# A four-layer graph attention kernel: heads' features on GpSimd, mask edges on VectorE, ten heads' denominators on ScalarE, another start

### What is the reference?

```python
# x: (16, 1024, 128) float32, adj: (1024, 1024) int32, about 3% ones
h = relu(layernorm(x)); x = x + L0(h, adj)   # masked attention, one head
h = relu(layernorm(x)); x = x + L1(h, adj)   # eight heads, below
h = relu(layernorm(x)); x = x + L2(h, adj)   # masked attention, one head, then elu
h = relu(layernorm(x)); x = x + L3(h, adj)   # masked attention, one head (adj == 0 masks)

def L1(x, adj, W, a, avg_w, avg_b):          # W: (8, 128, 128)
    hW = einsum('bnd,hde->hbne', x, W)
    s1 = einsum('hbnd,hd->hbn', hW, a[:, :D, 0]); s2 = einsum('hbnd,hd->hbn', hW, a[:, D:, 0])
    e = softmax(leaky_relu(s1[..., :, None] + s2[..., None, :], 0.2), axis=-1)
    att = where(adj > 0, e, -9e15)           # mask after the softmax: the denominator runs over all columns
    out_h = sigmoid(einsum('hbnm,hbmd->hbnd', att, hW))
    return einsum('hbnd,h->bnd', out_h, avg_w[0]) + avg_b[0]
```

### What does the change do?

- The features `v` of heads 1 to 15 (counted from 0) are made by GpSimd, one 128x1024 multiplication per head; before, ScalarE made those of heads by signs in 8 pieces and VectorE those of direct heads. GpSimd also adds the base to x, before ScalarE.
- Ten heads are direct instead of seven: 1, 3, 5, 6, 7, 8, 10, 12, 13, 15 instead of 3, 5, 7, 9, 11, 13, 15. The rows that these heads need are put in other buffers and asked for by another rule.
- `mask_ne`, which held signs, becomes 0 or 1 by a comparison on VectorE after the sixth tile of some heads; before, ScalarE squared it.
- At the start both halves of x of the first batch are asked for before the weights; ScalarE centres the first half, with the sign turned (which its relu undoes); ScalarE alone makes the features of the first map; TensorE's order and its idle matmuls change a little.

```diff
-DIRECT = tuple(FIRST_HEAD + i for i in (3, 5, 7, 9, 11, 13, 15))
+DIRECT = tuple(FIRST_HEAD + i for i in (1, 3, 5, 6, 7, 8, 10, 12, 13, 15))
 SIGN_HEADS = HEAD_MAPS - len(DIRECT)
...
-DEN_ROW_AFTER = {2: 1, 4: 2, 6: 3, 8: 4, 10: 5, 12: 6}
-SQUARES_AT = {1: (0, 2), 2: (2, 4), 4: (4, 5), 6: (5, 7), 8: (7, 8)}
+LATE_DEN_ROWS = FIRST_HEAD + 10
+EDGES_AT = 5
+EDGES_IN = {2: (0, 2), 3: (2, 3), 5: (3, 4), 6: (4, 6), 7: (6, 8)}
...
+def opens_signs(m):
+    return not is_direct(m) and all(is_direct(e) for e in range(FIRST_HEAD + H * batch_of(m), m))
...
+def centred_up_to(l, lo):
+    return pieces_up_to(l, lo) - 1
...
         row_bias, den_bias = sb("row_bias", [P, B, T, H]), sb("den_bias", [P, B, T, H])
+        late_row = h_part[:].rearrange("p a t d -> p (a t d)").bitcast(FP32)
         leaky_pair = work[:].rearrange("p t d -> p (t d)"), sb("leaky", [P, N])[:]
...
-            return h_t[:, 0 if d in (0, 2) else 1]
+            if DIRECT[d] < LATE_DEN_ROWS:
+                return h_t[:, 0] if d % 2 == 0 else v_raw[:].rearrange("p t d -> p (t d)")
+            return late_row if d % 2 == 0 else h_t[:, 1]
...
             sp.dma_start(x[:, 0, 0:TH], x_h[0, :, 0:TH]).then_inc(x_in[0], 16)
+            sp.dma_start(x[:, 0, TH:], x_h[0, :, TH:]).then_inc(x_in_rest, 16)
             sp.dma_start(w_out[:, 0], w_out_h[:, 0]).then_inc(w_loaded, 16)
             sp.dma_start(w_wide[:, 0, 0:D], w_in_h[:, 0, :]).then_inc(w_loaded, 16)
-            sp.dma_start(x[:, 0, TH:], x_h[0, :, TH:]).then_inc(x_in_rest, 16)
             sp.wait_ge(x_in[0], 16)
...
                 b, hd = batch_of(DIRECT[d]), head_of(DIRECT[d])
-                if d < 2:
-                    sp.wait_ge(cols_done, d + 1)
+                if d == 0:
+                    sp.wait_ge(cols_done, 1)
+                elif d == 1:
+                    sp.wait_ge(mean_done, 2)
+                    sp.wait_ge(v_ready, 1)
                 else:
-                    sp.wait_ge(direct_den, T * (d - 1 if d in (2, 3) else d))
+                    sp.wait_ge(direct_den, T * (d - 1))
+                if DIRECT[d] >= LATE_DEN_ROWS:
+                    sp.wait_ge(off_done, 2 * B)
+                    sp.wait_ge(cols_done, B)
                 sp.dma_start(den_row(d), row_exps_d[b, 1, hd:hd + 1].to_broadcast([P, N])).then_inc(den_row_in[d % 2], 16)
...
             spread_den_row(0)
+            spread_den_row(1)
             for m in range(FIRST_HEAD, LAST_HEAD + 1):
...
                     spread_row(m + 3)
-                if m - FIRST_HEAD in DEN_ROW_AFTER:
-                    spread_den_row(DEN_ROW_AFTER[m - FIRST_HEAD])
+                if m in DIRECT[:-2]:
+                    spread_den_row(DIRECT.index(m) + 2)
             for m in (MAPS - 2, MAPS - 1):
...
+            def features(m):
+                b, hd = batch_of(m), head_of(m)
+                pool.wait_ge(exps_ready, b + 1)
+                pool.wait_ge(h_ready, b + 1)
+                pool.wait_ge(tile_used, T * (m - 1))
+                nc.gpsimd.tensor_tensor(v[:, m % 2, :, 0:D], h[:, b],
+                                        batch_cols[:, b, U, :, hd].unsqueeze(2).to_broadcast([P, T, D]),
+                                        ALU.mult).then_inc(head_v_ready, 1)
+            def add_base(b):
+                pool.wait_ge(acc_read, 2 * (b + 1))
+                pool.wait_ge(stats_done, 2 * (norm_index(1, b) + 1))
+                pool.wait_ge(centred, centred_up_to(norm_index(1, b), TH))
+                pool.wait_ge(base_steps, 3)
+                nc.gpsimd.tensor_tensor(x[:, b], x[:, b], base1[:].unsqueeze(2).to_broadcast([P, T, D]),
+                                        ALU.add).then_inc(base_added, 1)
...
             split_weights(0)
+            features(FIRST_HEAD + 1)
+            add_base(0)
+            features(FIRST_HEAD + 2)
             inverse_root(1, 1)
+            features(FIRST_HEAD + 3)
+            features(FIRST_HEAD + 4)
+            add_base(1)
+            features(FIRST_HEAD + 5)
+            features(FIRST_HEAD + 6)
             split_weights(1)
+            for m in range(FIRST_HEAD + 7, FIRST_HEAD + H + 4):
+                features(m)
             inverse_root(2, 0)
+            for m in range(FIRST_HEAD + H + 4, LAST_HEAD + 1):
+                features(m)
             split_mean(LAST_HEAD + 1)
...
                 last.then_inc(first_moments, 1)
-                dve.wait_ge(first_moments, 1)
-                nc.vector.tensor_tensor(h[:, 0, 0:TH], x[:, 0, 0:TH], mom[:, 0, 0:TH, 0:1].to_broadcast([P, TH, D]),
-                                        ALU.subtract).then_inc(centred, 1)
                 row_stats(0, 0, 1)
...
                 for lo, hi in pieces(0)[1:]:
-                    nc.vector.tensor_tensor(h[:, 0, lo:hi], x[:, 0, lo:hi], mom[:, 0, lo:hi, 0:1].to_broadcast([P, hi - lo, D]),
+                    nc.vector.tensor_tensor(h[:, 0, lo:hi], mom[:, 0, lo:hi, 0:1].to_broadcast([P, hi - lo, D]), x[:, 0, lo:hi],
                                             ALU.subtract).then_inc(centred, 1)
...
                 if layer == 2:
-                    dve.wait_ge(head_v_ready, sign_index(FIRST_HEAD + H * (b + 1)))
+                    dve.wait_ge(head_v_ready, H * (b + 1))
                 nc.vector.tensor_tensor(h[:, b, ts], x[:, b, ts], mom[:, l, ts, 0:1].to_broadcast([P, TH, D]),
...
                 if layer == 2:
-                    dve.wait_ge(head_v_ready, sign_index(FIRST_HEAD + H * (b + 1)))
+                    dve.wait_ge(head_v_ready, H * (b + 1))
                 for half in range(2):
...
                 if m == 1:
-                    dve.wait_ge(later_value, T - 2)
+                    dve.wait_ge(later_value, T)
                 nc.vector.tensor_tensor(factor[:], v[:, par, :, D], rstd[:, l], ALU.mult).then_inc(factor_ready, 1)
+                if m == 0:
+                    return
                 dve.wait_ge(factor_ready, n + 1)
                 dve.wait_ge(v_copied, n + 1)
-                if m == 0:
-                    first_map_value(0)
-                    return
                 nc.vector.tensor_tensor(v[:, par, :, 0:D], v_raw[:], factor[:].unsqueeze(2).to_broadcast([P, T, D]),
...
-            def first_map_value(jt):
-                nc.vector.tensor_scalar(v[:, 0, jt, 0:D], v_raw[:, jt], factor[:, jt:jt + 1], None,
-                                        ALU.mult).then_inc(first_value, 1)
...
                 dve.wait_ge(sign_used, T * (si + 1))
-                if hd == 0:
+                if opens_signs(m):
                     nc.vector.tensor_reduce(totals[:].rearrange("p h c -> p (h c)"),
...
-            def direct_values(m):
-                b, hd = batch_of(m), head_of(m)
-                dve.wait_ge(exps_ready, b + 1)
-                dve.wait_ge(h_ready, b + 1)
-                dve.wait_ge(tile_used, T * (m - 1))
-                nc.vector.tensor_tensor(v[:, m % 2, :, 0:D], h[:, b], batch_cols[:, b, U, :, hd].unsqueeze(2).to_broadcast([P, T, D]),
-                                        ALU.mult).then_inc(direct_v_ready, 1)
+            def mark_edges(jt):
+                dve.wait_ge(adj_signed, T)
+                nc.vector.tensor_scalar(mask_ne[:, jt, :], mask_ne[:, jt, :], 0.0, None,
+                                        ALU.not_equal).then_inc(ne_made, 1)
...
             tile(0, 0)
-            first_map_value(1)
             tile(0, 1)
...
                         weigh(m - 3)
-                    if k == T - 1 and is_direct(m + 1):
-                        direct_values(m + 1)
+                    if k == EDGES_AT:
+                        for jt in range(*EDGES_IN.get(m - FIRST_HEAD, (0, 0))):
+                            mark_edges(jt)
                     if k == WORK_AT and m > FIRST_HEAD + 1:
...
+            def first_centre():
+                act.wait_ge(first_moments, 1)
+                for it in range(TH):
+                    nc.scalar.activation(h[:, 0, it, :], x[:, 0, it, :], ACT.Identity, bias=mom[:, 0, it, 0:1],
+                                         scale=-1.0).then_inc(first_centred, 1)
...
                 act.wait_ge(turned, pieces_up_to(l, lo))
-                nc.scalar.activation(h_t[:, b, lo * P:hi * P], turned_piece(layer, b, lo), ACT.Relu).then_inc(ht_ready, 1)
+                nc.scalar.activation(h_t[:, b, lo * P:hi * P], turned_piece(layer, b, lo), ACT.Relu,
+                                     scale=-1.0 if l == 0 else 1.0).then_inc(ht_ready, 1)
...
                 wait_for(act, v_ready, min(n - 1, B))
-                if n == 1:
-                    act.wait_ge(first_value, 2)
                 first, _, third = VALUE_BANKS[m]
...
-            def square_piece(jt):
-                act.wait_ge(gt_made, jt + 1)
-                nc.scalar.activation(mask_ne[:, jt, :], mask_ne[:, jt, :], ACT.Square).then_inc(ne_made, 1)
...
-            def add_base(b):
-                act.wait_ge(acc_read, 2 * (b + 1))
-                act.wait_ge(stats_done, 2 * (norm_index(1, b) + 1))
```

(53 more changed lines are left out.)

### What does the profiler show before the change?

One profiled execution on the slowest core, in us unless ns is written; L12 is line 12 of the kernel. 1 busy time (PEld: TensorE's weight loads), 2 busy tenths in 40 slices (PEclk: granted clock), 3 DMA queues, 4 the chain that ended last, 5 costly groups with the idle time before them and its releaser, 6 DMA issues.

```text
span 422.7 us, 6746 instructions; the slowest of 8 cores (419.7 to 422.7 us)
## 1 busy us (share of the span) xinstructions
PE 409.8 (97%) x2471; PEld 264.7 (63%) x2471; DVE 369.9 (88%) x628; ACT 317.2 (75%) x500; POOL 66.5 (16%) x79
## 2 busy tenths in 40 slices
PE   6999999999999999999999999999999999999995
PEld 5899874445545444454554545555445579999895
DVE  4899999899989998786997999888999997879793
ACT  2757568699999999989699898998899415446320
POOL 2060660200000230000000200000410002516150
PEclk9999999999999999999999999999999999999999
DMA  5960023062272324306113131530611200000011
GB/s 127 283 228 2 2 40 117 0 99 32 69 128 41 85 38 112 106 2 149 45 57 103 50 99 21 130 100 2 150 50 52 98 2 2 2 2 2 1 51 51
DMA packets 10465, 28.84 MB, mean 68 GB/s; under 512 B 2496, under 2 KB 3264, under 8 KB 10432
## 3 DMA queue, kind: packets, MB, share of 16 engines
q1 hardware_dynamic: 10288, 28.39, 26.2%
q10 hardware_dynamic: 144, 0.01, 0.0%
HBM read 27.15 MB, written 1.25 MB: 67 GB/s over the span
## 4 chain that ended last, share of the span: by engine, by line
PE 65%; DVE 16%; DMA 4%; issue 4%; ACT 1%; SPq 1%; DVEq 0%; ACTq 0%
PE ps L1679 36%; PE ps L1687 13%; DVE tiles L816 6%; PE ps L1808 5%; DMA scale_row<-scales_d 3%; PE ps L1771 3%; DVE work_t L926 2%; PE ps L1792 2%; PE ps L1570 2%; DVE work_t L929 1%; DVE stats L614 1%; PE ps L1546 1%; DMA scales_d<-scale_t 1%; DVE x_all L842 1%; SPq L457 1%
## 5 line engine op out<-in xcount | busy, mean ns | idle before, releaser
L1679 PE MATMUL ps<-tiles,v 128*128 128x512 f32 x512 | 227.4, 595 | 0.0
L816 DVE SCALAR_TENSOR_TENSOR tiles<-r_row,batch_cols,mask_gt 128x1024 f32<-128x1024 f32 x127 | 158.6, 1282 | 17.6 <-PE ps L1679 17.4
L1679 PEld LDWEIGHTS ps<-tiles,v 128*128 128x128 f32 x512 | 94.4, 190 | 107.5 <-issue 104.6
L1687 PE MATMUL ps<-v,tiles 128*128 128x129 f32 x768 | 92.4, 277 | 1.0 <-DVE tiles L816 0.6
L1687 PEld LDWEIGHTS ps<-v,tiles 128*128 128x128 f32 x768 | 88.5, 192 | 2.8 <-issue 2.6
L1359 ACT ACTIVATE sign<-r_row,batch_cols 128x1024 bf16<-128x1024 f32 x72 | 76.4, 1136 | 0.7 <-POOL weight_part L547 0.7
L508 POOL TENSOR_TENSOR rstd<-var_eps,minus_half 128x8 f32<-128x8 f32 x8 | 17.2, 2148 | 188.1 <-DVE var_eps L625 112.7
L1808 PEld LDWEIGHTS ps<-w_heads,work_t 128*128 128x128 f32 x256 | 30.5, 192 | 12.0 <-issue 11.0
L816 DVE SCALAR_TENSOR_TENSOR tiles<-r_row,q,mask_gt 128x1024 f32<-128x1024 f32 x29 | 37.1, 1299 | 0.5
L1808 PE MATMUL ps<-w_heads,work_t 128*128 128x128 f32 x256 | 31.9, 277 | 2.6 <-DVE work_t L929 2.1
L1369 ACT ACTIVATE leaky<-h_t,row_bias 128x1024 f32<-128x1024 f32 x28 | 31.9, 1141 | 0.2
(11 more groups left out here) (185 smaller groups left out, 383.3 us busy)
## 6 DMA issues: line engine op xcount, KB each, us to landing
scale_row<-scales_d SPq DMA_DIRECT2D x16, 512.0 KB, 4.5
r_row<-row_exps_d SPq DMA_DIRECT2D x15, 512.0 KB, 7.3
tiles<-adj_t_in SPq DMA_DIRECT2D x7, 512.0 KB, 13.1
h_t<-row_exps_d SPq DMA_DIRECT2D x7, 512.0 KB, 8.9
scales_d<-scale_t SPq DMA_DIRECT2D x64, 1.0 KB
out<-x_all SPq DMA_DIRECT2D x4, 256.0 KB, 2.1
off<-w_out_in SPq DMA_DIRECT2D x1, 640.0 KB, 12.1
x_all<-x_in SPq DMA_DIRECT2D x2, 256.0 KB, 4.2
```

Source lines behind the costliest of these rows:

```text
L816: nc.vector.scalar_tensor_tensor(tiles[:, k, :], r_row[:, m % ROWS, :], q_j, mask[:, k, :], ALU.max, ALU.mult).then_inc(tile_ready, 1)
L1679: last = nc.tensor.matmul(acc_t(m, half), v[:, m % 2, k, 0:D], tiles[:, k, half * HALF:(half + 1) * HALF], start=(k == 0), stop=(k == T - 1))
L1687: last = nc.tensor.matmul(acc(m, it, 0, V1), tiles[:, k, it * P:(it + 1) * P], v[:, m % 2, k, 0:V1], start=new_bank, stop=(k == T - 1), sk ...
```

### How long did it take before?

| | |
|---|---|
| time, median of 3 runs | 424.3 us (423.86 to 424.65) |
| time of the profiled execution | 424.49 us |
| its span on the slowest core | 422.7 us (cores: 419.7 to 422.7) |
| busy: TensorE, VectorE, ScalarE, GpSimd | 409.8, 369.9, 317.2, 66.5 us |
| ScalarE features of heads by signs, L1347 | 64 instructions, 19.4 us busy |
| ScalarE squares of mask pieces, L1252 | 8 instructions, 8.1 us busy |
| ScalarE base added to x, L1317 | 2 instructions, 2.3 us busy |
| tanh of a head, L1394 | 15 instructions, 15.3 us busy |
| tiles of heads by VectorE, L816 | 127 instructions, 1282 ns mean |
| rows for the exponentials, `h_t<-row_exps_d` | 7 transfers, 8.9 us from issue to landing (median) |
| granted clock of TensorE, mean of the slowest core | 0.998 |

### Faster or slower?

Change in run time: +2.9%.

The changed kernel takes 437.09 us (median of 6 runs, 434.89 to 437.5), the kernel before 424.48 us (6 runs, 423.86 to 424.83): a ratio of 1.0288, 95% interval 1.0263 to 1.0313. It is slower by 12.6 us; the forecast was 420.6 us. The profiled execution took 434.89 us, the shortest of the six.

The account below looks back on a forecast made before the run. TensorE was taken to set the order between about 58 and 340 us, VectorE as second limit. Sum: 424.3 - 2.9 (sign sums) - 2 (VectorE) - 0.8 (start) + 2 (wait for ScalarE) = 420.6 us, range 415.5 to 426.5.

Parts of the forecast that it names:

- VectorE gives up work, worth 2 us: In the heads, VectorE sheds seven feature products and three sign readings, takes eight mask edges: 7 to 9 us net, 2 counted.
- GpSimd has 16 us per head for one product and should not be late: In the heads, GpSimd has about 16 us for each feature product, so no delay was counted.
- The way to slower: Head 9's signs hold TensorE 8 us or more, or GpSimd's products slow VectorE's tiles: 427 us; chance of slower 0.24.
- Three sign sums less, 2.9 us: On TensorE's chain, three heads lose their block of sign sums, 0.98 us each: 2.9 us saved.
- a wait of 2 us for ScalarE: After heads 5 to 8 by exponentials with late rows, head 9's signs arrive late; TensorE waits about 2 us.
- The start, 0.8 us: At the start, both halves of x asked for first and half the centring on ScalarE save about 0.8 us.

### Why was the prediction wrong?

Measured were 437.1 us against 424.5 us before, and forecast were 420.6 us. **The main cause: GpSimd's 15 feature products of 128x1024 hold up VectorE, which in several of the heads has hardly any slack** (busy for 17.26 of 18 us in 131 to 149 us before). With seven eighths of each product left out, and all else as changed, the kernel took 426.0 us: 11.1 of the 12.6 us are those products. Put alone into the kernel before, they made it 433.3 us from 424.4 us.

- *VectorE gives up work, worth 2 us.* This step failed. It counted the seven products of 1.22 us that leave VectorE and not what it pays in return; in the sum, the hold of VectorE by GpSimd stood at nothing. A tile that ran into a product took 2.35 to 2.98 us instead of 1.28 us, and the 127 tiles of the heads took 176.8 us instead of 158.6 us. VectorE's busy time went up by 13.0 us where a fall of 7 to 9 us was forecast; with the products cut to an eighth it did fall, by 4.4 us. The Trainium skill has the rule, in "SBUF — State Buffer", section "SBUF: two separate sides": a port pair of the two engines is locked for a whole instruction, between a GpSimd instruction that reads the core's memory (SBUF) and a VectorE instruction with two inputs there. The traces agree: the tile begun at 104.44 us ended 1.07 us after the product that ran until 105.72 us, and with GpSimd only writing zeros the tiles were back at 1308 ns and the kernel at 427.2 us.
- *GpSimd has 16 us per head for one product and should not be late.* True and beside the point (a head takes even 17.8 us, fifteen of them from 58.5 to 325.4 us before): no engine is recorded as waiting for the features. The forecast asked whether the product is ready in time and not whom it stops while it runs.
- *The way to slower.* The forecast named both true mechanisms, late heads in ScalarE or products that slow VectorE's tiles, in one sentence at 427 us; the second alone cost 11 us. It was priced too low, and without a row: no product of that size by GpSimd was in the trace before.
- *Three sign sums less, 2.9 us, and a wait of 2 us for ScalarE.* A net gain of 0.9 us was forecast; it is a net loss, and no run shows the 2.9 us by themselves. With seven direct heads instead of ten and all else as changed the kernel took 433.4 us, 3.7 us less than with ten; with the products cut to an eighth the difference was 2.3 us (426.0 against 423.7 us). That ScalarE comes late behind four heads of exponentials was right; the size was off, and the place another: not the signs of head 9 but the tanh of head 6, which lies in ScalarE's order behind the exponentials of head 7 and most of head 8. It came at 218.7 us instead of 204.1 us, after ScalarE had waited 7.2 us for a row.
- *The start, 0.8 us.* VectorE's first tile came 1.1 us sooner on the traced core (12.97 against 14.11 us), but the last product of the first map began at 39.00 against 39.07 us, and the heads at 58.5 us in both. The gain is gone by the fourth tile (17.68 against 17.70 us): VectorE waited 0.66 and 0.35 us before it for mask pieces from ScalarE, which were there in time before.
- *What no term had: the clock.* After two gaps TensorE was granted 0.50 of its clock for a few microseconds; 16 matmuls of 6.87 us took 8.83 us, 16 of about 2 us took 3.47 us. That is 3.5 us in which TensorE was slower on that core, right behind the gaps.

The relief itself brought nothing that is seen. With seven direct heads and only an eighth of the products the kernel took 423.7 us, ratio 0.9978 (0.9952 to 1.0003), though ScalarE and VectorE were then free of 28 us of features. So GpSimd's products without their side effect would hardly have made this kernel faster either.

### What carries over to other kernels?

Before work goes to an idle GpSimd, look at what the instruction reads and at what VectorE does meanwhile: a product that reads its two inputs from the memory that both engines use stops VectorE's two-input instructions while it runs. Here a tile lost 1.1 to 1.7 us by it, and, with this part alone put into the kernel before, VectorE's busy time grew by 1.4 us per product where VectorE would have needed 1.2 us itself. Where VectorE has slack the loss may be made good, where it has none it reaches the end. GpSimd's share of busy time (16% before) doesn't show this; a test with the product cut short, or replaced by a write, does. And work that is made equal in sum may not be equal in sequence: four dear heads in a row, whose rows are asked for late, hold what is written behind them, here a tanh.

### What was not expected of the hardware?

- Products by GpSimd come mostly in two lengths, 1.91 us where they ran beside small steps or began first, and 2.92 us where a VectorE tile was under way: GpSimd too waits for VectorE.
- Even steps with tiny operands are held by a product: a 128x8 step with a usual 0.23 us took 1.44 us, a 128x8 scaling with a usual 0.17 us took 1.90 us beside a product of 1.98 us. A reciprocal of 128x8 and a transpose of 128x32 beside another product took their usual 0.20 and 0.21 us.
- A memset doesn't spare every VectorE instruction. The 128x8 scaling, which has one tensor as input, took 0.84 us instead of 0.17 us both times that a memset ran beside it, and ended 0.03 us after the memset; the 128x8 step with two tensors as inputs kept its 0.23 us beside another memset.
- The 18.3 us of products that VectorE makes itself cost 7.7 us of time (433.7 against 426.0 us), so less than half of VectorE's added work reached the end; of GpSimd's, 11.1 us did.
